# Two transformer layers with gated residuals on one core: the first feed-forward and layer norm 3 move beside the other group's experts, and the dispatch weights are spread by DMA through DRAM

**Profile.** One profiled execution on the slowest core, in us unless ns is written; L12 is line 12 of the kernel. 1 busy time (PEld: TensorE's weight loads), 2 busy tenths in 40 slices (PEclk: granted clock), 3 DMA queues, 4 the chain that ended last, 5 costly groups with the idle time before them and its releaser, 6 DMA issues. The chain is left out here.

```text
span 441.2 us, 8786 instructions
## 1 busy us (share of the span) xinstructions
PE 375.6 (85%) x3427; PEld 302.8 (69%) x3427; DVE 285.2 (65%) x863; ACT 229.9 (52%) x396; POOL 78.0 (18%) x144
## 2 busy tenths in 40 slices
PE   0699987879999999699999998899988975574796
PEld 0578885667879777577788677778877764443475
DVE  3736735767996567767985667567865676692433
ACT  2666636836755548365565646456752560353240
POOL 3942005030200123402001050400002222100100
PEclk9999998899999999999999999899999996998599
DMA  6731320100132000201120000001230000000000
GB/s 191 222 77 51 92 57 22 48 0 3 63 81 56 1 1 23 71 1 51 50 83 16 1 24 25 0 2 51 51 97 1 0 1 25 0 1 0 2 0 24
DMA packets 19776, 17.26 MB, mean 39 GB/s; under 512 B 5512, under 2 KB 17432, under 8 KB 19608
## 3 DMA queue, kind: packets, MB, share of 16 engines
q1 hardware_dynamic: 19736, 16.71, 13.7%
HBM read 15.53 MB, written 1.18 MB: 38 GB/s over the span
## 5 line engine op out<-in xcount | busy, mean ns | idle before, releaser
L612 POOL TENSOR_TENSOR b_rs<-b_mv,eps 128x4 f32<-128x4 f32 x12 | 3.1, 260 | 231.3 <-DVE b_mv L781 231.3
L1421 PE MATMUL ps<-down_w,hid 128*128 128x128 f32 x320 | 42.5, 282 | 0.6 <-ACT hid L1110 0.6
L1421 PEld LDWEIGHTS ps<-down_w,hid 128*128 128x128 f32 x320 | 38.1, 191 | 6.8 <-issue 4.1
L1037 ACT COPY qT<-ps 128x512 f32<-128x512 f32 x32 | 18.7, 586 | 39.7 <-PE ps L1248 39.7
L1031 ACT ACTIVATE probs<-ps 120x512 f32<-120x512 f32 x64 | 33.2, 602 | 7.9 <-PE ps L1220 7.9
L858 DVE TENSOR_REDUCE mx<-ps 128x4 f32<-128x480 f32 (+1 forms) x64 | 20.6, 385 | 23.9 <-PE ps L1330 23.8
L956 DVE TENSOR_TENSOR hid<-ps,hid 128x512 f32<-128x512 f32 x32 | 21.6, 684 | 18.4 <-PE ps L1413 18.4
L1220 PE MATMUL ps<-qT,kT 64*120 64x128 f32 x512 | 31.9, 274 | 0.2 <-DVE kT L743 0.2
L1220 PEld LDWEIGHTS ps<-qT,kT 64*120 64x120 f32 x512 | 29.3, 180 | 3.7 <-issue 3.7
L1259 PE MATMUL ps<-wo_s,qT 128*128 128x128 f32 x256 | 30.6, 276 | 1.1 <-DVE qT L760 1.1
L1110 ACT ACTIVATE hid<-ps 128x512 f32<-128x512 f32 x40 | 23.9, 598 | 14.4 <-PE ps L1133 12.1
(11 more groups left out here) (222 smaller groups left out, 907.9 us busy)
## 6 DMA issues: line engine op xcount, KB each, us to landing
rb<-rden_rows SPq DMA_DIRECT2D x32, 256.0 KB, 3.9
c_in<-in_ctx_dram SPq DMA_DIRECT2D x8, 240.0 KB, 3.5
x_in<-in_x_dram SPq DMA_DIRECT2D x4, 256.0 KB, 3.3
kT<-in_L_xattn_Wkv_dram SPq DMA_DIRECT2D x1, 1024.0 KB, 8.0
hid<-in_L_ffn_w_dram SPq DMA_DIRECT2D x2, 512.0 KB, 5.4
out_dram<-xs SPq DMA_DIRECT2D x4, 256.0 KB, 2.4
kT<-in_L_xattn_Wq_dram SPq DMA_DIRECT2D x1, 512.0 KB, 5.9
wo_s<-in_L_xattn_Wo_dram SPq DMA_DIRECT2D x1, 512.0 KB, 7.2
```

What stands on the lines that cost most here:

```text
L1037: act.copy(qT[:, 4 * i:4 * i + 4, b * N:(b + 1) * N], bank(("av", b, i)).rearrange("p (a n) -> p a n", a=4))\
L1421: last = pe.matmul(bank("down4")[:, b * D:(b + 1) * D], hid[:, i, b * N:(b + 1) * N], down_w[:, i, :], start=(i == EB and b == 0), stop=(i ...
```

**Old kernel.**

| what | value |
| --- | --- |
| time, median of 3 runs (lowest to highest) | 449.47 us (447.39 to 451.91) |
| the profiled execution's own time, and its span | 442.95 us, 441.2 us |
| TensorE matmuls, busy | 375.6 us (85%) |
| VectorE, busy | 285.2 us (65%) |
| ScalarE, busy | 229.9 us (52%) |
| GpSimd, busy | 78.0 us (18%) |
| granted TensorE clock, mean of the span | 0.961 |
| TensorE busy and clock, 262.0 to 366.5 us | 92.68 of 104.5 us, 0.98 |
| TensorE busy and clock, 366.5 to 441.0 us (last group's layer "b") | 51.60 of 74.5 us, 0.84 |
| DMA rate, highest of 40 slices, and mean | 222 GB/s, 39 GB/s |
| the matmul that spreads dispatch weights (L1413) | 32 of 383 ns |

**Task.**

```python
x = x + tanh(g_xattn[0]) * xattn0(layernorm(x), ctx)    # 16 heads of 64
x = x + tanh(g_ffn[0])   * ffn0(layernorm(x))           # layer norm 2
x = x + tanh(g_xattn[1]) * xattn1(layernorm(x), ctx)    # layer norm 3; strided keys
x = x + tanh(g_ffn[1])   * moe(layernorm(x))            # layer norm 4

def ffn0(x):
    s = einsum('btd,dm->btm', x, Win) + bin_            # m = 64
    h = relu(s[..., None] * W1 + b1)                    # 16 inner values for each m
    g = einsum('btmh,mh->btm', h, W2) + b2
    return einsum('btm,md->btd', g, Wout) + bout

def moe(x):                                             # 16 experts of 64 units
    shared = (silu(x @ sfc1.T) * (x @ sfc2.T)) @ sfc3.T
    top_w, top_idx = top_k(x @ gate_w.T, 2); top_w = softmax(top_w)
    dispatch = zeros(T, 16).at[arange(T)[:, None], top_idx].add(top_w)
    h = silu(einsum('td,ehd->teh', x, w1))
    return einsum('teh,te,edh->td', h, dispatch, w2) + shared
```

**Modification.** The sum of the eight units becomes eight matmuls against blocks of `w2blk` (the second matrix spread out, made once), followed by one ScalarE copy with the bias. The units have buffers of their own (`kT` and one more), as has the turned input of the first feed-forward (`xt2_hi`, `xt2_lo`). The second matrix (`a_down2`) and layer norm 3 (`a_ln3_stats`, `a_ln3`) stand in the expert stage of the same round. The list of pieces is reordered around that. `dT` is float32 with 16 rows instead of two halves of float16 with 32; it is stored to DRAM and read back with eight DMAs of 256 KB, each of which writes the same rows to 64 partitions of `qT` or `probs`. VectorE multiplies from there. Two of eight query copies and one more key copy are put on VectorE, and the experts' down matmuls wait for a semaphore of their own. The unit buffers, semaphore counts and bank tables follow; they are not shown.

```diff
-        disp, disp_h = sb("disp", [P, GB, E]), sb("disp_h", [P, GB, E], F16)
-        dparts = sb("dparts", [P, GB, 32])
-        dT = sb("dT", [32, TOK], F16)
-
-
-        exp_sel32 = xs[0:32, 2:4].rearrange("p x b d -> p (x b) d")
+        disp = sb("disp", [P, GB, E])
+        dT = sb("dT", [E, TOK])
+        disp_rows = nc.dram_tensor("disp_rows", [E, TOK], F32).ap()
+        probs_flat = probs_all[:, :, :, :].rearrange("p c i n -> p (c i n)")
+
+        def spread_disp(i):
+            return qT[:, 2 + i, :] if i < PAIRS - 2 else probs_flat[:, (i - PAIRS + 2) * TOK:(i - PAIRS + 3) * TOK]
...
-            yield from [("a_xb",), ("n_load",)]
-            for i in range(EARLY_Q, PAIRS):
-                yield ("a_q", i)
-            yield from [("a_k", 0), ("a_k", 1), ("b_down2",), ("b_ln3_stats",), ("a_k", 2), ("b_ln3",), ("b_k1",), ("b_kmask",), ("a_k", 3)]
-            yield from [("b_v1", 0), ("b_vd", 0), ("a_k", 4), ("b_v1", 1), ("b_vd", 1), ("b_v1", 2), ("b_vd", 2), ("b_turn3",)]
-            yield from [("a_k", 5), ("a_k", 6), ("b_q1",), ("a_k", 7), ("b_v1", GB - 1)]
-            yield from [("b_scores", 0), ("b_shift", 0), ("b_vd", GB - 1), ("a_scores", 0)]
-            yield from [("a_exp", 0, 0), ("a_exp", 0, 1), ("a_exp", 0, 2), ("b_exp", 0), ("a_exp", 0, 3), ("a_v", 0), ("a_vc", 0)]
+            yield from [("a_xb",), ("n_load",), ("b_k1",), ("b_kmask",), ("a_q", 2), ("a_q", 3), ("b_turn3",), ("b_v1", 0), ("b_vd", 0)]
+            yield from [("a_q", 4), ("b_q1",), ("a_q", 5), ("b_v1", 1), ("b_vd", 1), ("a_q", 6), ("a_q", 7), ("b_v1", 2), ("b_vd", 2)]
+            for i in range(5):
+                yield ("a_k", i)
+            yield from [("b_v1", 3), ("b_vd", 3), ("b_scores", 0), ("b_shift", 0), ("a_k", 5), ("a_k", 6), ("a_k", 7), ("b_exp", 0)]
             for b in range(GB):
-                if b > 0:
-                    yield from [("a_scores", b), *[("a_exp", b, c) for c in range(4)]]
-                yield from [("b_probs", b), ("a_clamp", b), ("b_sums", b)]
+                yield from [("a_scores", b), *[("a_exp", b, c) for c in range(4)], ("b_probs", b), ("a_clamp", b), ("b_sums", b)]
+                if b == 0:
+                    yield from [("a_v", 0), ("a_vc", 0)]
                 if b + 1 < GB:
                     yield from [("a_v", b + 1), ("a_vc", b + 1)]
                 else:
...
                 yield from [("a_rden", b), ("a_av", b)]
                 if b < 3:
                     yield [("n_norm_stats",), ("n_norm",), ("a_late_up2",)][b]
-                if b > 0:
+                if b in (1, 2):
                     yield ("a_norm", b - 1)
                 if b + 1 < GB:
                     yield ("b_exp", b + 1)
             yield from end_steps()
 
         def end_steps():
-            yield from [("b_merge",), ("a_wo", 0, 0), ("b_merge_turn",), ("n_affine",), ("a_wo", 0, 1), ("a_norm", 3), ("b_out1",), ("b_ln4_stats",)]
-            yield from [("n_split", 0), ("a_wo", 1, 0), ("a_wo", 1, 1), ("a_wo", 2, 0), ("a_wo", 2, 1), ("b_ln4",), ("a_wo", 3, 0), ("a_wo", 3, 1)]
-            yield from [("a_c3t",), ("n_q", 0), ("b_turn4",), ("n_q", 1), ("b_gate",)]
+            yield from [("b_merge",), ("a_wo", 0, 0), ("b_merge_turn",), ("n_affine",), ("a_norm", 2), ("a_wo", 0, 1), ("b_out1",), ("b_ln4_stats",)]
+            yield from [("a_norm", 3), ("a_wo", 1, 0), ("a_wo", 1, 1), ("a_c3t",), ("a_wo", 2, 0), ("a_wo", 2, 1), ("b_ln4",), ("n_split", 0), ("a_c3",)]
+            yield from [("a_wo", 3, 0), ("a_wo", 3, 1), ("b_turn4",), ("n_q", 0), ("a_x1",), ("b_xt_lo",), ("b_gate",), ("n_qc", 0), ("n_q", 1)]
+            yield from [("a_ln2_stats",), ("b_gate_turn",), ("n_qc", 1)]
             for i, name in enumerate(up4_order):
-                if i == 2:
-                    yield from [("n_q", 2), ("b_gate_turn",)]
                 yield ("b_dT",) if name == "dT" else ("b_up4", name[1])
-            yield from [("a_x1",), ("b_bc", 0), ("b_bc", 1), ("a_late", 1), ("a_late", 2)]
-            yield from [("b_down4", EB + j) for j in range(SB)]
+                if i == 5:
+                    yield ("a_xbias",)
+                if i == 7:
+                    yield ("a_ln2",)
+            yield from [("a_turn2",), ("b_bc", 0), ("b_bc", 1), ("a_gather",), ("a_late", 1), ("a_late", 2)]
+            yield from [("b_down4", EB), ("a_s2",), *[("a_up2", j) for j in range(UNITS)], ("a_c3s",), ("b_down4", EB + 1)]
             for i in range(EB):
                 yield ("b_down4", i)
                 if i + 2 < EB:
                     yield ("b_bc", i + 2)
-                if i == 0:
-                    yield ("a_ln2",)
-                if i == 2:
-                    yield from [("a_turn2",), ("a_c3",), ("a_gather",)]
-                if i == 3:
-                    yield from [("a_s2",), *[("a_up2", j) for j in range(UNITS)]]
-                if i > 4:
-                    yield ("a_g2", i - 5)
-            yield from [("n_split", 1), ("a_late", 3), *[("a_g2", i) for i in range(3, 6)], ("b_out",), ("a_g2", 6), ("a_g2", 7)]
-
-        EARLY_Q = 3
-        Q_ON_DVE = ()
-        K_ON_DVE = (2, 4, 6)
+                if i in (3, 4):
+                    yield from [("a_g2", 2 * (i - 3)), ("a_g2", 2 * (i - 3) + 1)]
+                if i == 6:
+                    yield from [("a_down2",), ("a_ln3_stats",)]
+            yield from [("b_out",), ("a_ln3",), ("n_split", 1), ("a_late", 3), ("a_table",)]
+        EARLY_Q = 2
+        Q_ON_DVE = (4, 6)
+        K_ON_DVE = (0, 2, 4, 6)
 
         def tail_steps():
 
-            yield from [("b_down2",),
-                        ("b_ln3_stats",), ("b_k1",), ("b_v1", 0), ("b_vd", 0), ("b_v1", 1), ("b_vd", 1), ("b_ln3",), ("b_turn3",),
-                        ("b_v1", 2), ("b_vd", 2), ("b_v1", 3), ("b_vd", 3), ("b_kmask",), ("b_q1",)]
+            yield from [("b_k1",), ("b_kmask",), ("b_turn3",), ("b_v1", 0), ("b_vd", 0), ("b_v1", 1), ("b_vd", 1), ("b_q1",),
+                        ("b_v1", 2), ("b_vd", 2), ("b_v1", 3), ("b_vd", 3)]
...
+            def b_dT(t):
+                wait_moved(sp, "dT", t)
+                for c in range(EB // 2):
+                    wait(sp, f"disp{c}_loaded", t, 0)
+                sp.dma_start(disp_rows, dT[:]).then_inc(sems["disp_stored"], 16)
+                wait(sp, "disp_stored", t, 16)
+                rows = disp_rows.rearrange("(i s) n -> s i n", s=2)
+                for c in range(EB // 2):
+                    for s in range(2):
+                        half = slice(64 * s, 64 * s + 64)
+                        if c < EB // 2 - 1:
+                            dst = qT[half, 2 + 2 * c:4 + 2 * c, :]
+                        else:
+                            dst = probs_flat[half, 0:2 * TOK].rearrange("p (i n) -> p i n", i=2)
+                        sp.dma_start(dst, rows[s, 2 * c:2 * c + 2].partition_broadcast(64)).then_inc(sems[f"disp{c}_loaded"], 16)
...
+                for i in range(UNITS):
+                    last = dve.tensor_scalar(w2blk[:, i, :], same_unit[:], fcol[:, 2, i:i + 1], None, ALU.mult)
+                last.then_inc(s_late_done, 1)
...
-            def a_g2(t, i):
-
-                if i < UNITS - 1:
-                    wait(dve, "hid_ready", t, i + 1)
-                else:
-                    wait_moved(dve, "s2", t)
-                if i == 0:
-                    dve.tensor_scalar(g2[:], hid2[0], fcol[:, 2, 0:1], b2col[:, 0:1], ALU.mult, ALU.add).then_inc(sems["g2_step"], 1)
-                else:
-                    wait(dve, "g2_step", t, i)
-                    dve.scalar_tensor_tensor(out=g2[:], in0=hid2[i], scalar=fcol[:, 2, i:i + 1], in1=g2[:], op0=ALU.mult, op1=ALU.add)\
-                        .then_inc(sems["g2_step"], 1)
...
-                dve.tensor_tensor(disp[:], pick[:, 0], pick[:, 1], ALU.add).then_inc(sems["gate_step"], 1)
-                wait(dve, "gate_step", t, 6)
-                dve.tensor_copy(disp_h[:], disp[:]).then_inc(sems["gate_step"], 1)
-                wait(dve, "gate_step", t, 7)
-                dve.tensor_copy(dparts[:, :, 0:E], disp_h[:])
-                dve.tensor_tensor(dparts[:, :, E:2 * E], disp[:], disp_h[:], ALU.subtract).then_inc(sems["dparts_ready"], 1)
+                dve.tensor_tensor(disp[:], pick[:, 0], pick[:, 1], ALU.add).then_inc(sems["disp_ready"], 1)
...
             def b_bc(t, i):
-                wait_full(dve, ("bc", i), t)
+                wait(dve, f"disp{i // 2}_loaded", t, 32)
                 wait_moved(dve, ("up4", i), t)
-                dve.tensor_tensor(hid[:, i, :], bank(("bc", i)), hid[:, i, :], ALU.mult).then_inc(moved_of(("bc", i)), 1)
+                dve.tensor_tensor(hid[:, i, :], spread_disp(i), hid[:, i, :], ALU.mult).then_inc(sems["dispatched"], 1)
...
+            def a_g2(t, part):
+                if part == UNITS // 2 - 1:
+                    wait_full(act, "g2", t)
+                    act.activation(g2[:], bank("g2"), ACT.Identity, bias=b2col[:, 0:1]).then_inc(moved_of("g2"), 1)
...
```

(100 more changed lines are left out.)

54 lines of the change are left out of this document (21 added, 33 removed).

**After the run.** The kernel now needs 6.0% more time.

The changed kernel took 474.75 us (median; 470.46 to 479.74) where the kernel before took 449.45 us on the same chips. The ratio is 1.0602, with a 95% interval of 1.0537 to 1.0667: 6% slower. The profiled execution took 474.23 us, its span 472.5 us at a mean granted clock of 0.937 (0.961 before).

What follows compares the result with a forecast made beforehand. TensorE was taken as busiest (85%), idling near the change mostly on the chain from second-expansion units to layer norm 3. The terms -10 - 6 + 3 + 3 = -10 us took 449.47 to about 440 us, range 431 to 450.

Steps and rivals of the forecast that it cites:

- The last round: Last stage, before the first scores: finishing the chain to layer norm 3 beside the experts saves 10 us of 17.4 us.
- the 7 us that were forecast: Last stage, between experts and first scores: only k1, key masks, turned input and q1 remain, about 7 us.
- Inner rounds: Boundaries between inner groups: chain stalls of 1.27 and 2.12 us at each go; about 3 us saved twice, 6 in all.
- nearly even: TensorE's matmuls: losing 32 broadcast matmuls at about 0.31 us each nearly balances gaining eight blocked f32 matmuls a group.
- The first group: First group, no experts to hide the chain: TensorE waits for units taking 5.6 us on ScalarE; about 3 us lost.
- The end: Last stage: store by 426, first broadcast pair 430, last 438; the last expert run starts about 3 us later than 435.64.
- The rival: Expert stages: broadcasts at 134 GB/s, 16 us a group; four stages lose 4 to 5 us each; 0.13 slower by over 1%.
- the forecast rate: Dispatch-weight broadcasts through DRAM: 2 MB at 222 GB/s, the best rate of the page, take 9.4 us.
- Inner groups hide more of it behind the feed-forward: Inner groups' broadcasts through DRAM: the feed-forward covers more of the transfer than in the last stage; no size given.

**Why the prediction was wrong.**

The forecast was 440 us, a gain of 10; the kernel took 474.75 us, a loss of 6%. The main cause is that the change put waits in front of TensorE. The chain to layer norm 3 now has less work of TensorE beside it at the start of a round, so that TensorE waits 3.86 us in front of its transposes in each inner round (2.12 before) and 4.75 us in the first group (2.11 before). And the experts wait for their dispatch weights on the way through DRAM, 2.46 to 3.86 us a round, where TensorE had waited 0.6 us in the whole kernel. With four queries moved ahead of the wait for layer norm 3, and nothing else altered, the changed kernel went from a ratio of 1.060 to 1.032 (461.88 us). Without the transfers it went to 1.015 (457.85 us). With both mended and three quarters of the blocked sum left out it reached 0.979 (437.53 us), below the kernel before, which does more work: 10 us of broadcast matmuls alone.

- **The last round: 10 us saved was forecast, from the wait of 5.71 us before the second matrix and the chain behind it.** This step failed. It took for granted that a piece listed in the expert stage runs beside the experts, at no cost to them. Behind the experts the round did get shorter: 17.4 us to the scores before (362.06 to 379.50), 10.7 us after (397.59 to 408.28), though not the 7 us that were forecast, since the second matrix stands behind the seventh expert of eight and TensorE still waits 4.49 us for layer norm 3. But the expert stage itself, from the transposes of the dispatch weights, grew from 16.4 to 24.6 us (345.70 to 362.06, 372.95 to 397.59), by the waits for the broadcasts and by the blocked sum. So 6.8 us were won behind it and 8.3 us lost in it. Without the transfers this round took 29.3 us, against 33.8 us before.
- **Inner rounds: 3 us saved in each was forecast; each lost 9 to 10 us.** The 2.12 us before were not the chain's alone, as the forecast took them to be: normalizing was done at 279.97, and the transposes began at 281.45, behind VectorE's copies of value products. The old list had keys, k1 and value products between the second matrix and the transposes for layer norm 3; the new one has one expert, k1 and two queries, and the wait there grew from 2.12 to 3.86 us. The list at the start of a round was never costed piece by piece. The slower clock behind the longer wait adds to it. To this came, in the second inner round, 3.86 us of waiting for broadcasts, about 1.4 us more at their pace (32 expert instructions in 5.25 us, where 24 had taken 2.88 us), a wait of 1.20 us for key copies on VectorE, and 1.2 us by which the blocked sum exceeds the broadcast matmuls that went.
- **The blocked sum: "nearly even" with the broadcast matmuls.** A term that was mis-sized. Each 512-column f32 matmul is two instructions 0.234 us apart, so that a group's sum takes 3.7 us, against 2.5 us for the eight broadcasts. With three quarters of it left out, the three rounds with experts took 1.3, 3.0 and 4.3 us less in the profile. The kernel still took 471.47 us, as the first group took 2.2 us more and the last group's stage, with unchanged instructions, 4.4 us more at a granted clock of 0.68 instead of 0.84. Why these two moved is not shown.
- **The first group: 3 us lost was forecast, 13.6 us measured** at its first scores. Right in kind, too small in size, and the largest loss of any stretch. The queries that had run between the feed-forward's products and the second matrix now follow, and TensorE waits 4.53 us for layer norm 2, 1.63 us for the units and 4.75 us for layer norm 3. Moving four queries ahead gave 4.5 us of that back (106.16 at the first scores, against 110.67). No kernel here mends the rest.
- **The end: 3 us later was forecast; 2.6 us measured.** This step held. From the transposed weights the first pair was forecast to take 6 us and the last 14 us; they took 6.5 and 13.4 us (452.64 to 459.17 and to 466.07).
- **The rival was slow broadcasts, at 134 GB/s, with the time near 454 us.** Its own sum was off: four stages at 4 to 5 us on top of 440 make 456 to 460. And the broadcasts were not slow: a window of an expert stage shows 211 GB/s with all DMA engines busy. The loss came without that: near the forecast rate the transfers still cost 20 us when added alone to the kernel before (468.01 us, ratio 1.044), since in the three rounds TensorE ran out of other work for 3.65 to 3.96 us, and in the last group's expert stage for 5.30 us. "Inner groups hide more of it behind the feed-forward" stood for a term put at nothing, and failed: in the changed kernel experts waited 2.46, 3.86 and 2.59 us in the three rounds, against 3.78 us in the end stage, which has no feed-forward. The feed-forward's blocked sum stands behind experts that themselves wait for the broadcasts, so it can't cover them.

How the loss divides between the halves depends on which is taken first. The order with matmul broadcasts has a ratio of 1.051, DRAM alone in the old order 1.044, both 1.060. By the profiles the change lost 36.5 us in the first group, the three rounds and the end, and won 5.2 us elsewhere. Of the 36.5 us, 27.2 us are there with the new order and matmul broadcasts (13.0 in the first group, 15.8 in the two inner rounds), so the transfers add 9.3 us; with DRAM alone in the old order 20.5 us are there, so the order adds 16.0 us. What stays open is why the transfers cost twice as much in the old order, and the 11.7 us that the first group still loses with the queries moved ahead, no transfers and the shorter sum.

**What to carry to other kernels.**

Each engine runs its list in order, so moving a chain "beside" other work helps only if enough independent work stands between its last link and its user in the list. Count that work in microseconds from the trace on both sides of the move, also where the moved pieces came from. The broadcast through DRAM replaced 2.5 us of matmuls by 12 us of transfer, whose first pair was in use 7.8 us after the store was issued (271.89 to 279.70): at least so much other work for TensorE would have had to stand behind the request, and no kernel here had it. Putting back what a part replaced prices the exchange (0.9% here, with matmul broadcasts), leaving the part out prices the part (4.5%): do both. And compare stretch by stretch, since a stage that no edit touched moved by over 4 us between profiles.

**What the hardware showed that was not expected.**

- Normalizing four tiles on VectorE took 3.22 us with GpSimd's additions beside it, and 1.11 us in the same round of the same kernel for layer norm 2. Timelines of VectorE and GpSimd in the changed kernel:

```profile
270.42 1.11 DVE L798 TENSOR_SCALAR b_nrm<-xs,b_mv,b_rs 128x128 f32<-128x128 f32 x4
...
296.93 1.26 POOL L630 TENSOR_TENSOR xbias<-xs,bo_b 128x512 f32<-128x512 f32 x1
...
297.00 3.22 DVE L798 TENSOR_SCALAR b_nrm<-xs,b_mv,b_rs 128x128 f32<-128x128 f32 x4 [0.78 <-POOL b_rs L618]
298.15 1.26 POOL L612 TENSOR_TENSOR xb<-x_in,bo_b 128x512 f32<-128x512 f32 x1
```

  The change put both additions right beside this step of the chain; before, it took 1.69 us in this round, beside smaller operations of GpSimd. In the last round, where only one of the two additions stands there, it took 2.46 us. The Trainium skill, "SBUF — State Buffer", section "Who interferes with whom", says that VectorE and GpSimd share one pair of ports under an exclusive lock; the 3.22 us, which end after the second addition does, agree with that. The first addition of each round, for the feed-forward's residual, does the same to a small step on the way to the dispatch weights, 1.25 us instead of 0.17 us before:

```profile
266.51 1.30 POOL L625 TENSOR_TENSOR xbias<-xs,bout_b 128x512 f32<-128x512 f32 x1
266.58 1.25 DVE L926 TENSOR_SCALAR ex<-ex 128x4 f32<-128x4 f32 x1 [0.81 <-POOL ex L663]
```

  No run here moved the additions away, so the share in the total was not measured.

- A wait costs more than itself. Behind the wait of 3.86 us the fused value products started 0.42 us apart (300.88, 301.30) and the granted clock was 0.56 from 300.27 to 303.44, mostly the lower level, 1.2 GHz. Behind the one of 1.09 us the same products started 0.22 us apart and the clock was 1.00 from 290.25 to 293.00, the 2.4 GHz level. The queries moved ahead shortened the wait by 2.8 us and this part of the round by 4.2 us (19.5 to 15.3).
- The last group's stage from its first scores to the transposes of its dispatch weights has the same TensorE work in all eight profiles. It took 43.1 to 43.2 us at a granted clock of 0.80 to 0.84 in three of them, the kernels before and after the change among these, and 47.4 to 47.8 us at 0.68 in the other five. Which it is decides over 4 us of a total, more than several parts of this change cost. What sets it is not shown; executions of one kernel differ by as much (with matmul broadcasts 466.68 us at a mean clock of 0.952, 471.33 us at 0.931).
